# Row sums and squares of four units on ScalarE, unit 0's normalisation split, and a later wait in the key projection

## What was changed

- Statistics of units 1 to 4 leave VectorE. ScalarE makes them in two passes between its mask copy and its key copy of rounds 3 to 6: a copy scaled by -1/D that accumulates minus the mean, and a square with that as bias that accumulates the sum of squares. GpSimd takes the deviation from them.
- Unit 0 keeps `bn_stats` and `bn_aggr` on VectorE, now ahead of the gate of unit 4's round, and VectorE subtracts its mean. ScalarE scales the result in round 3, in place of GpSimd.
- In rounds 3 to 6 GpSimd computes the deviation before it spreads the keys (`kxb`); in round 2 and round 7 it still comes behind.
- K1 of units 4 to 7 starts its first product without `gT_ok`, and waits for it ahead of the second.

```diff
+        y_less = sb("y_less", [P, 2 * TILES + 1, D])
+        less_mean = sb("less_mean", [P, UNITS, 1])
+        squares = sb("squares", [P, UNITS, 1])
...
 
         def gated(u):
             return TILES <= u < UNITS
+
+
+        def summed(u):
+            return 1 <= u <= TILES
+
+        def nth_moments(u):
+            return 1 if u == 0 else u - TILES + 1
...
                 if g < TILES - 2:
-                    sp.wait_ge(norm_ok, TILES + g + 1)
+                    sp.wait_ge(norm_ok, TILES + g)
...
             def deviation(u):
-                pool.wait_ge(mv_ok, u + 1)
-                pool.tensor_scalar(veps[:, u], mv[:, u, 1:2], EPS, None, ALU.add).then_inc(veps_ok, 1)
+                if summed(u):
+                    pool.wait_ge(squares_ok, u)
+                    pool.tensor_scalar(veps[:, u], squares[:, u], 1.0 / D, EPS, ALU.mult, ALU.add).then_inc(veps_ok, 1)
+                else:
+                    pool.wait_ge(mv_ok, nth_moments(u))
+                    pool.tensor_scalar(veps[:, u], mv[:, u, 1:2], EPS, None, ALU.add).then_inc(veps_ok, 1)
                 pool.wait_ge(veps_ok, u + 1)
                 pool.tensor_tensor(rstd[:, u], veps[:, u], minus_half[:], ALU.pow).then_inc(rstd_ok, 1)
 
             def normed(u):
-                deviation(u)
                 pool.wait_ge(rstd_ok, u + 1)
-                pool.tensor_scalar(h[:, u + TILES], y[:, u], mv[:, u, 0:1], rstd[:, u], ALU.subtract,
-                                   ALU.mult).then_inc(norm_ok, 1)
+                if summed(u):
+                    pool.tensor_scalar(h[:, u + TILES], y[:, u], less_mean[:, u], rstd[:, u], ALU.add,
+                                       ALU.mult).then_inc(norm_ok, 1)
+                else:
+                    pool.tensor_scalar(h[:, u + TILES], y[:, u], mv[:, u, 0:1], rstd[:, u], ALU.subtract,
+                                       ALU.mult).then_inc(norm_ok, 1)
 
             for t in range(UNITS):
+                if TILES - 1 <= t < LAST:
+                    deviation(t - 2)
                 spread_keys(t)
-                if t >= 2:
+                if t in (2, LAST):
+                    deviation(t - 2)
+                if t >= 3:
                     normed(t - 2)
             deviation(LAST - 1)
...
+            def first_normed():
+                act.wait_ge(less_ok, 1)
+                act.wait_ge(rstd_ok, 1)
+                act.activation(h[:, TILES], y_less[:, 0], ACT.Copy, scale=rstd[:, 0]).then_inc(first_norm_ok, 1)
+
+            def moments(u):
+
+                act.wait_ge(y_ok, u + 1)
+                act.activation(y_less[:, 2 * u - 1], y[:, u], ACT.Copy, scale=-1.0 / D,
+                               accum_out=less_mean[:, u]).then_inc(mean_ok, 1)
+                act.wait_ge(mean_ok, u)
+                act.activation(y_less[:, 2 * u], y[:, u], ACT.Square, bias=less_mean[:, u],
+                               accum_out=squares[:, u]).then_inc(squares_ok, 1)
...
             for t in range(UNITS):
                 if t >= 1:
                     values(t - 1)
+                if t == TILES - 1:
+                    first_normed()
                 if t + 1 < UNITS:
                     turned_h(t + 1)
                 if t >= 1:
                     exps(t - 1)
                     other_images(t)
+                if 3 <= t < LAST:
+                    moments(t - 2)
                 keys(t)
...
             def residual(u):
                 dve.wait_ge(y_ps, u + 1)
                 if u >= TILES:
-                    dve.wait_ge(norm_ok, u - TILES + 1)
+                    dve.wait_ge(first_norm_ok, 1)
+                if u > TILES:
+                    dve.wait_ge(norm_ok, u - TILES)
                 dve.tensor_tensor(y[:, u], Y[:, 0:D], h[:, u], ALU.add).then_inc(y_ok, 1)
 
             def values(u):
                 else:
                     dve.wait_ge(y_ok, u + 1)
                     dve.bn_stats(st[:, u], y[:, u]).then_inc(st_ok, 1)
-                dve.wait_ge(st_ok, u + 1)
+                dve.wait_ge(st_ok, nth_moments(u))
                 dve.bn_aggr(mv[:, u], st[:, u]).then_inc(mv_ok, 1)
+
+            def first_less():
+                dve.wait_ge(mv_ok, 1)
+                dve.tensor_scalar(y_less[:, 0], y[:, 0], mv[:, 0, 0:1], None, ALU.subtract).then_inc(less_ok, 1)
 
             def last_normed(u):
                 dve.wait_ge(rstd_ok, u + 1)
             for t in range(LAST):
                 if t >= 1:
                     turned_probs(t - 1)
+                if t == 2:
+                    moments(0)
+                    first_less()
                 if gated(t + 1):
                     two_greatest(t + 1)
-                if t >= 2:
-                    moments(t - 2)
-                if gated(t + 1):
                     weighted(t + 1)
                 if t >= 1:
                     context(t - 1)
                 if u < TILES:
                     pe.wait_ge(emb_ok, u + 1)
                 else:
-                    pe.wait_ge(norm_ok, u - TILES + 1)
+                    pe.wait_ge(first_norm_ok, 1)
+                if u > TILES:
+                    pe.wait_ge(norm_ok, u - TILES)
                 if u >= 2:
                     pe.wait_ge(hT_ok, u if u > TILES else u - 1)
                 for c in range(2):
                     pe.wait_ge(w2_in, 16)
                     pe.wait_ge(bb_in, 16)
                     pe.wait_ge(lb_in, 16)
-                if u >= TILES:
-                    pe.wait_ge(gT_ok, u - TILES + 1)
                 parts = projection(u)
                 for i, (w, a) in enumerate(parts):
+                    if i == 1 and gated(u):
+                        pe.wait_ge(gT_ok, u - TILES + 1)
                     last = pe.matmul(CX[:, K1:K1 + P], w[:, KC:KC + P], a, start=(i == 0), stop=(i == len(parts) - 1))
                 last.then_inc(k1_ps, 1)
 
```

More of the change, by code:

```diff
@@ L152, in tower @@
                              "hw_ok")]
-        kxb_ok, veps_ok, rstd_ok, norm_ok = [sem(n) for n in ("kxb_ok", "veps_ok", "rstd_ok", "norm_ok")]
+        kxb_ok, veps_ok, rstd_ok, norm_ok, first_norm_ok, less_ok, mean_ok, squares_ok = [
+            sem(n) for n in ("kxb_ok", "veps_ok", "rstd_ok", "norm_ok", "first_norm_ok", "less_ok", "mean_ok",
+                             "squares_ok")]
         mask_ps, mask_ok, mask_in, bc_ps, last_vy_ok, last_ok, out_done = [
```

## The program it belongs to

```python
h = x_patches @ W + b + pos_emb                      # 512 x 192
h = layernorm(h + attn(h, Wq, Wk, Wv, Wo))           # layer 1, softmax within an image's 16 tokens
probs   = softmax(h @ Wg.T + bg)                     # 8 experts
combine = top2(probs)                                # the two greatest, the others 0
hw      = (h @ A.T + ba) * combine                   # rank 16 each
qkv     = h @ Wqkv.T + bqkv + 2 * (hw @ Bm + combine @ bb)
out     = softmax(q @ k.T / 4) @ v @ Wproj.T + bproj # within an image
return layernorm(h + out)
# layernorm(x) = (x - mean(x)) / sqrt(var(x) + 1e-5), per token
```

## Baseline

| | |
|---|---|
| median of 3 runs | 68.19 us (68.07 to 69.0) |
| the profiled execution: its own time, its span | 68.33 us, 66.1 us |
| TensorE (PE) busy | 57.6 us, 87% of the span |
| VectorE (DVE) busy | 43.0 us, 65% |
| ScalarE (ACT) busy | 30.1 us, 45% |
| GpSimd (POOL) busy | 26.4 us, 40% |
| granted TensorE clock | full in all 40 slices |
| stretches from one unit's K1 to the next's, units 4 to 7 | 6.64, 6.41, 6.42 us, TensorE busy 6.20, 6.19, 6.20 us of them |
| a ScalarE copy of 32x192 elements (L297) | 0.33 us |
| the accumulator read behind a ScalarE exponential (L318) | 0.19 us |
| GpSimd `rstd` (L243); `veps` (L241) | 0.57 us; 0.22 us |

### One profiled run, no edit

One profiled execution on the slowest core, in us unless ns is written; L12 is line 12 of the kernel. 1 busy time (PEld: TensorE's weight loads), 2 busy tenths in 40 slices (PEclk: granted clock), 3 DMA queues, 4 the chain that ended last, 5 costly groups with the idle time before them and its releaser, 6 DMA issues.

```text
span 66.1 us, 1867 instructions
## 1 busy us (share of the span) xinstructions
PE 57.6 (87%) x729; PEld 49.6 (75%) x729; DVE 43.0 (65%) x128; ACT 30.1 (45%) x97; POOL 26.4 (40%) x53
## 2 busy tenths in 40 slices
PE   3999999999899998697799979998999999989400
PEld 3999997876685985595599749976997697879300
DVE  3800000541495987978987798789878995988640
ACT  0090000336599486255593559356924794150000
POOL 6997002104206038407900780078008807900540
PEclk9999999999999999999999999999999999999999
DMA  0899999960000000000000000000000010010011
GB/s 0 236 404 410 350 298 263 286 151 10 0 0 0 0 10 0 0 0 0 0 10 5 5 0 0 0 10 0 0 0 0 10 59 0 0 59 10 0 59 59
DMA packets 2730, 4.47 MB, mean 68 GB/s; under 512 B 281, under 2 KB 1753, under 8 KB 2722
## 3 DMA queue, kind: packets, MB, share of 16 engines
q1 hardware_dynamic: 2002, 2.95, 15.3%
q10 hardware_dynamic: 720, 1.41, 6.1%
HBM read 3.96 MB, written 0.39 MB: 66 GB/s over the span
## 4 chain that ended last, share of the span: by engine, by line
PE 53%; DVE 20%; POOL 9%; issue 8%; ACT 5%; POOLq 1%; DVEq 0%
PE ps_cx L537 9%; PE ps_qk L548 7%; PE ps_y L636 6%; PE ps_t L488 5%; POOL kxb L235 5%; PE ps_qk L496 4%; PE ps_cx L496 3%; PE ps_v L496 3%; PE ps_g L573 3%; PE ps_t L509 3%; PE ps_y L496 2%; DVE st L405 2%; PE ps_cx L625 2%; PE ps_g L580 2%; DVE hw L439 2%
## 5 line engine op out<-in xcount | busy, mean ns | idle before, releaser
L235 POOL TENSOR_TENSOR kxb<-k,head 64x512 f32<-64x512 f32 x8 | 8.3, 1033 | 26.0 <-ACT k L281 26.0
L297 ACT ACTIVATE vy<-ps_v 32x192 f32<-32x192 f32 x30 | 9.8, 327 | 0.4
L548 PE MATMUL ps_qk<-hT,weights 97*128 97x128 f32 (+2 forms) x60 | 8.6, 274 | 0.0
L548 PEld LDWEIGHTS ps_qk<-hT,weights 97*128 97x128 f32 (+2 forms) x60 | 7.9, 190 | 0.0
L562 PE MATMUL ps_v<-weights,hT 97*128 97x192 f32 (+2 forms) x32 | 6.6, 329 | 0.0
L248 POOL TENSOR_SCALAR h<-y,mv,rstd 128x192 f32<-128x192 f32 x6 | 6.2, 1026 | 0.7
L537 PE MATMUL ps_cx<-hT,weights 97*128 97x128 f32 (+2 forms) x32 | 5.5, 295 | 1.0 <-DVE cx L376 0.3
L537 PEld LDWEIGHTS ps_cx<-hT,weights 97*128 97x128 f32 (+2 forms) x32 | 4.2, 189 | 2.9 <-issue 2.5
L488 PE MATMUL ps_t<-idle 128*128 128x128 bf16 x59 | 5.4, 268 | 1.0 <-DVE idle L443 1.0
L353 DVE TENSOR_TENSOR h<-ps_qk,pos 128x192 f32<-128x192 f32 x1 | 0.4, 358 | 8.8 <-PE ps_qk L496 8.8
L362 DVE TENSOR_REDUCE top<-ps_s 128x12 f32<-128x384 f32 x8 | 4.3, 544 | 2.3 <-PE ps_s L607 2.3
(11 more groups left out here) (103 smaller groups left out, 121.5 us busy)
## 6 DMA issues: line engine op xcount, KB each, us to landing
xw<-in_xw ACTq DMA_DIRECT2D x3, 352.0 KB, 6.1
xw<-in_xw SPq DMA_DIRECT2D x2, 352.0 KB, 5.0
weights<-in_w SPq DMA_DIRECT2D x2, 288.0 KB, 8.0
weights<-in_w SPq DMA_DIRECT2D x1, 576.0 KB, 9.6
out<-h SPq DMA_DIRECT2D x4, 96.0 KB, 1.6
lb<-in_lb SPq DMA_DIRECT2D x1, 288.0 KB, 7.8
xw<-in_xw SPq DMA_DIRECT2D x1, 224.0 KB, 3.1
posb<-in_posb ACTq DMA_DIRECT2D x1, 192.0 KB, 8.4
```

The costliest lines, as they stand in the source:

```text
L235: pool.tensor_tensor(kxb[:, u], k2[:, u].unsqueeze(1).to_broadcast([DB, GROUP, P]), head4[0:DB].unsqueeze(2).to_broadcast([DB, GROUP, P]), ...
L297: last = act.activation(vy[32 * m:32 * m + 32, u % 2, :, m, 0:HD], V[32 * m:32 * m + 32, 0:D].rearrange("p (h d) -> p h d", h=HEADS), ACT. ...
L548: last = pe.matmul(out[:, c:c + P], w[:, c:c + P], a, start=(i == 0), stop=(i == len(parts) - 1))
```

## Forecast, written ahead of the run

TensorE, busy 6.2 us of 6.4, was taken to bound the rounds that change. Gains of 0.8 + 0.5 + 0.95 = 2.25 us, less 0.4 us for costs, gave 66.35 us, range 65.7 to 67.3 us.

## On the chip

The kernel now needs 3.4% less time.

The changed kernel takes 66.17 us (65.76 to 66.53, 4 runs), against 68.39 us of the kernel before beside it. The ratio is 0.966, with a 95% interval of 0.961 to 0.972: faster, by 2.2 us. The profiled execution took 65.76 us with a span of 63.7 us. In this document a ratio leaves out the slow executions, those over 1.5% above the fastest of the same kernel, while a median is of all of them.

What follows compares the result with a forecast made beforehand.

Steps and rivals of the forecast that it cites:

- K1's later wait: Ahead of K1, four times: its first product moves into the 0.38 us gap, saving some 0.24 us each, about 0.95 us.
- What bounds the kernel: In the rounds that change: TensorE is the bound, busy 6.2 us of 6.4, and only its idle gaps can be won.
- Unit 4 turned earlier, statistics out of the same round: By unit 4's transposes of `hw`: the 0.61 us wait goes, VectorE passes on perhaps 0.45 us; with statistics gone, some 0.8 us.
- Statistics in the later rounds: Gate's series, rounds 4 to 6: without statistics TensorE waits less for `hw`, 0.3 us, then 0.1 us in each later round.
- Costs on ScalarE and GpSimd: ScalarE's passes (about 0.95 us) meet a 1.20 us gap, GpSimd's deviation (0.9 us) precedes `kxb`; 0.4 us taken off.
- The way to the slow side: ScalarE's squares cost far more (a pair of 2 us), last scores some 0.65 us late in four rounds: 68.5 us.

## Afterwards

### Why the prediction was right, and which terms of it were not

The change made the kernel faster by 2.2 us (66.17 us against 68.39 us, ratio 0.966, interval 0.961 to 0.972). The prediction said 66.35 us, with 65.7 to 67.3 us as the range. The main cause is that the row statistics left VectorE's gate series: putting them back, with GpSimd's part as it goes with them and the rest of the change in place, cost 1.13 us between unit 2's K1 and the last normalisation. K1's later wait is worth 0.58 us in the same way and the split normalisation of unit 0 0.41 us.

The three make 2.12 us; the traces of the kernel before and after differ by 2.10 us over that stretch (42.22 and 40.12 us). Each part takes idle time of TensorE at another place: ahead of K1's weights, ahead of the transposes of `hw`, and ahead of the turn of unit 4 (the transposes of its input). For K1's wait a run shows that it stands by itself: alone on the kernel before it gave 0.56 us. That the totals agree so closely is in part luck. Up to unit 4's K1 the three parts, undone one at a time, cost 0.81 us where the change had gained 1.03 us, and from there to unit 7's K1 1.41 us where it had gained 1.18 us. By the rows, the first difference lies where unit 0's split and the statistics meet ahead of the same transposes of `hw`: TensorE waited 0.62 us there before, 0.35 us with the change, 0.21 us with unit 0 put back. The second fits the pause of VectorE and GpSimd's late normalisation, told below.

- **What bounds the kernel.** The prediction took TensorE as the bound, busy 6.2 us of each 6.4 us, with its gaps as all there is to win. In the changed kernel that holds: the rounds take 6.09 us, TensorE is busy in all of a 6 us stretch inside them, and the chain of work that ended last stays on TensorE from 30.41 us, the transposes of unit 4's `hw`, to 53.98 us, the last scores. In the kernel before it was only nearly so: there the chain left TensorE in each of these rounds for the gate's series, and once more for ScalarE's copy of it back (in round 5 from 42.36 to 44.68 us and from 45.13 to 45.85 us). That is why a shorter series won anything, and TensorE's own work is why the 0.5 us less of VectorE's work per round, the statistics and the aggregation, won only about 0.14 us in a plain round.
- **Unit 4 turned earlier, statistics out of the same round: forecast some 0.8 us together.** From unit 2's K1 to unit 4's the trace lost 1.03 us (4.63 + 6.78 against 4.77 + 5.61 us), of which about 0.19 us is K1's wait, so 0.84 us. The turn comes with no idle time ahead of it instead of 0.61 us; that only a part of this would reach the end held as well, and it was 0.41 us. The subtraction of the mean on VectorE, on which the prediction put no price of its own, lasted 0.79 us and moved unit 3's K1 back by 0.14 us.
- **Statistics in the later rounds: forecast 0.3, 0.1 and 0.1 us.** From one K1 to the next, rounds 4, 5 and 6 got shorter by 0.53, 0.32 and 0.33 us; less what K1's wait is worth in the same rounds (0.16, 0.18 and 0.18 us) that leaves 0.37, 0.14 and 0.15 us. Each is a little more than was forecast. The prediction counted nearly nothing in the last two because the matmuls of the transposes of `hw` print no idle time there. Their weight loads do, in the kernel before in round 6:

```profile
51.10 0.14 PEld L580 LDWEIGHTS ps_g<-ident,hw 128*128 128x128 f32 x1 [0.25 <-DVE hw L439]
```

  In the changed kernel this row (L629) prints none. Part of round 4's gain is not the work of the statistics: VectorE paused for 0.25 us inside that gate series, with only its own operation before it named as the cause. All three kernels profiled with the statistics in the series have such a pause in round 4 (0.25, 0.35 and 0.23 us) and none of the five without them has. Why it is there stays open.
- **What the statistics are worth: more than the prediction gave them.** Its terms for them (0.5 us, and the share of the first round, which measured 0.23 us) come to about 0.7 us. Putting them back cost 1.13 us: 0.50 us in round 4, where the pause was 0.35 us that time, and 0.27 us in round 6. There it is GpSimd: with the statistics on VectorE the deviation started only after `kxb`, the normalisation took 1.02 us and ended at 46.04 us, and the turn of the next unit was 0.12 us later against its K1 than in the round before. In a round of 6.4 us this didn't show; in one of 6.2 us it does. The same happened with K1's later wait alone on the kernel before: its last round gained 0.08 us instead of 0.2 us. With the statistics on ScalarE neither the order nor the longer operation of GpSimd matters: each put back by itself left the stretch within 0.06 us.
- **K1's later wait: forecast 0.24 us in each of four rounds, 0.95 us.** This is the term that was mis-sized most: a round gains 0.16 to 0.19 us, because 0.20 of the 0.38 us gap ahead of K1's weight loads is issue time that stays with no wait to blame. The tail behind unit 7's K1 gives back 0.11 us. ScalarE begins its value copies after the gate is copied back, and K1 now no longer waits for that, so that ScalarE is later against TensorE; in round 7 the key copy starts 2.37 us after K1 instead of 2.27 us, and the loads of the last scores wait for `kxb`. In the trace of the changed kernel:

```profile
52.07 0.28 ACT L304 ACTIVATE k<-ps_qk 64x128 f32<-64x128 f32 x1
52.43 1.03 POOL L247 TENSOR_TENSOR kxb<-k,head 64x512 f32<-64x512 f32 x1 [2.84 <-ACT k L304]
53.52 0.15 PEld L656 LDWEIGHTS ps_s<-kxb,q 64*32 64x32 f32 x8 [0.20 <-POOL kxb L247]
```

  The last row is the wait: 0.20 us of idle time that GpSimd's `kxb` ended. With K1's wait put back ahead of its first product, this row printed none.
- **Costs on ScalarE and GpSimd: forecast 0.4 us of loss.** Too much, but they were not nothing. ScalarE's two passes take 1.03 us (0.35 and 0.45 us, and an accumulator read of 0.19 us behind each). The forecast had 0.95 us, though its own prices, 0.33 and 0.19 us twice, make 1.04 us. In rounds 4 to 6 they fit the gap: the key copy follows the last read after 0.08 us, with no idle time printed, and TensorE waits for nothing of it. In round 3 they lie on the chain of work that ended last: the passes, the key copy and ScalarE's exponential of the gate (`ge`) follow one another, and VectorE's `grec` starts as the accumulator read behind `ge` ends.

```profile
29.35 0.17 DVE L474 TENSOR_TENSOR ps_g<-ps_g,lg 128x8 f32<-128x8 f32 x1
29.39 0.19 ACT L355 ACTIVATION_READ_ACCUMULATOR ge<-lg 128x1 f32 x1
29.61 0.17 DVE L480 RECIPROCAL grec<-gsum 128x1 f32<-128x1 f32 x1
```

  From the first of these rows to the last it is 0.26 us; with unit 0 back on GpSimd it was 0.12 us. So an estimate of the cost there is 0.14 us, part of the 0.35 us that TensorE still waits for `hw`. The Trainium skill, "ScalarE: Activation LUTs", section "What ACT_TABLE_LOAD costs", gives 186 ns + 0.833 ns an element for an activation with immediate scale and bias, and about 280 ns instead of 186 ns with a bias read per partition; for 192 elements that is an estimate of 346 and 440 ns, and the trace agrees to 14 ns with 349 and 454 ns. The deviation ahead of the keys cost next to nothing: with it behind, the stretch was 0.06 us shorter.
- **The way to the slow side** was a pair of passes of 2 us. It measured 1.03 us, and no table load stands between the exponential, the copy and the square.

Up to unit 7's K1 the gains were forecast as 0.8 + 0.5 + 0.95 = 2.25 us and measured as 0.84 + 0.66 + 0.71 = 2.21 us. That these sums agree so well is luck: K1's wait fell short by 0.24 us and the statistics made up most of it. Of the 0.4 us that was taken off, 0.11 us showed in the tail, so that the gain in the traces was 2.10 us against the 1.85 us forecast.

### What to carry to other kernels

When one engine is busy in nearly all of a round, read what a shorter helper series can win from that engine's own gap at the place where it waits, not from the work taken out of the series: here 0.5 us of VectorE's work gave about 0.14 us a round. Look for that gap in the weight loads' rows too, as the matmuls' rows can print none. Moving a wait can be worth half as much as an offload (here 0.58 against 1.13 us): the first part of a product that doesn't need the late operand can run before the wait, and its worth is the gap less the issue time that stays (here 0.38 less 0.20 us). As a round gets shorter, the next engine behind it (here GpSimd's normalisation before the turn, and ScalarE's lead in the last round) comes up; look for it in the trace before adding up gains.

### What the runs showed of the hardware

- GpSimd's operation on 128x192 float32 with two scalars per partition takes 0.50 us as add and mult and 1.00 to 1.03 us as subtract and mult. A run that changed only the sign of the mean and this pair showed it, with `kxb` in front of it in both.
- VectorE's subtraction of a scalar, 128x192 float32 between SBUF tensors, took 0.79 us while GpSimd spread keys (`kxb`, until 24.91 us, 0.12 us before the subtraction ended). A comparable operation with two scalars took 0.38 us near the end, where GpSimd had only operations of one element:

```profile
60.24 0.22 POOL L257 TENSOR_SCALAR veps<-mv 128x1 f32<-128x1 f32 x1
60.30 0.38 DVE L458 TENSOR_SCALAR h<-y,mv,rstd 128x192 f32<-128x192 f32 x1 [0.16 <-POOL rstd L259]
```

  The Trainium skill, "GPSIMD Engine Reference", section "8. Key points", says that GpSimd shares its SBUF interfaces with VectorE and gets into contention with VectorE's instructions in a 2-port performance mode or with two SBUF inputs. These rows fit that; no run here moved the subtraction away from GpSimd's work, so it isn't shown.
